# Group normalisation split by channel half, with units, stores and loads in another order

**Profiler page.** How to read it: one execution, slowest core, us unless ns; L and a number is a source line. 1 busy time by engine, 2 the same in 40 slices (tenths; PEclk the granted TensorE clock), 3 DMA queues, 4 the chain that set the end, 5 groups by cost and what they waited for, 6 DMA issues and landing times.

```text
span 1151.5 us, 18956 instructions
## 1 busy us (share of the span) xinstructions
PE 950.2 (83%) x7200; PEld 370.1 (32%) x7200; DVE 919.7 (80%) x1803; ACT 812.5 (71%) x1152; POOL 352.9 (31%) x323
## 2 busy tenths in 40 slices
PE   5689979898888988879798887879888887988870
PEld 4433323333333323323233332323323332332320
DVE  2589878979898887979789797978979897897960
ACT  0148778777777868767686877768677776868780
POOL 3000240514324141512414151341414224141527
PEclk9989999999999999999999999999999999999995
DMA  9480296895959698695959869596995959599438
GB/s 346 173 324 6 66 348 245 277 352 199 378 211 351 224 332 309 212 349 182 367 207 339 320 212 357 193 335 219 329 321 182 370 208 353 210 329 324 186 147 328
DMA packets 57594, 308.63 MB, mean 268 GB/s; under 512 B 6816, under 2 KB 8096, under 8 KB 57248
## 3 DMA queue, kind: packets, MB, share of 16 engines
q1 hardware_dynamic: 57504, 307.42, 73.4%
HBM read 156.40 MB, written 150.99 MB: 267 GB/s over the span
## 4 chain that ended last, share of the span: by engine, by line
DVE 31%; PE 26%; DMA 22%; ACT 10%; issue 6%; POOL 4%; SPq 0%; POOLq 0%; DVEq 0%
DMA out<-ring 13%; DVE ring L864 10%; PE acc_ps L475 9%; DMA ring<-in_x 8%; PE lg_ps L431 6%; DVE Tlow L842 5%; POOL ring L344 4%; DVE T L828 3%; ACT acc_ps L629 3%; ACT junk L607 3%; PE tr_ps L452 3%; PE acc_ps L483 3%; DVE E L794 3%; ACT L592 2%; PE acc_ps L490 2%
## 5 line engine op out<-in xcount | busy, mean ns | idle before, releaser
L629 ACT ACTIVATE acc_ps<-acc_ps,gb,gs 128x1024 f32<-128x1024 f32 (+1 forms) x288 | 335.2, 1164 | 250.4 <-PE acc_ps L483 248.8
L475 PE MATMUL acc_ps<-T,Wt 128*128 128x512 f16 (+1 forms) x1728 | 471.4, 402 | 27.1 <-DVE ring L864 26.4
L344 POOL TENSOR_SCALAR ring<-ring,aff 128x1536 f32<-128x1536 f32 x176 | 288.2, 1648 | 247.8 <-DVE Tlow L842 211.6
L864 DVE SCALAR_TENSOR_TENSOR ring<-acc_ps,ring 128x1024 f32<-128x1024 f32 (+1 forms) x288 | 344.4, 1196 | 14.2 <-PE acc_ps L490 12.8
L607 ACT ACTIVATE junk<-ring 128x1024 bf16<-128x1024 f32 (+1 forms) x288 | 298.5, 1037 | 3.2 <-DVE ring L864 1.3
L475 PEld LDWEIGHTS acc_ps<-T,Wt 128*128 128x128 f16 x1728 | 142.7, 98 | 309.6 <-issue 127.7
L431 PE MATMUL lg_ps<-ring,A 128*32 128x384 f32 x1536 | 157.4, 530 | 73.9 <-DMA ring<-in_x 60.3
L842 DVE COPY Tlow<-T 16x1598 f16<-16x1598 f16 (+5 forms) x288 | 193.1, 671 | 4.3
L483 PE MATMUL acc_ps<-Tlow,Wt 64*128 64x512 f16 x576 | 187.1, 404 | 0.0
L490 PE MATMUL acc_ps<-T,Wt 64*128 64x512 f16 x576 | 182.2, 396 | 3.6 <-ACT acc_ps L629 3.6
L329 POOL TENSOR_TENSOR aff<-gst 128x2 f32<-128x2 f32 x16 | 3.1, 193 | 528.7 <-DVE gst L878 528.7
(11 more groups left out here) (108 smaller groups left out, 552.1 us busy)
## 6 DMA issues: line engine op xcount, KB each, us to landing
ring<-in_x SPq DMA_DIRECT2D x192, 768.0 KB, 7.0
out<-ring SPq DMA_DIRECT2D x176, 768.0 KB, 8.3
out<-staged SPq DMA_DIRECT2D x16, 768.0 KB, 8.7
ring<-in_pos SPq DMA_DIRECT2D x1, 4096.0 KB, 14.4
ring<-in_kwT SPq DMA_DIRECT2D x1, 256.0 KB, 2.8
ring<-in_vwT SPq DMA_DIRECT2D x1, 256.0 KB, 3.0
ring<-in_qw SPq DMA_DIRECT2D x1, 256.0 KB, 3.9
ring<-in_owT SPq DMA_DIRECT2D x1, 256.0 KB, 4.4
```

The source lines that it names most:

```text
L344: nc.gpsimd.tensor_scalar(normalised(j, u), place(j, u), aff[:, 2, h:h + 1], aff[:, 4, h:h + 1], ALU.mult, ALU.add).then_inc(norm_done, 1)
L475: nc.tensor.matmul(acc, Wt[:, h * PASSES + dx, :], T[:, k % 2, 1 + y0:1 + y0 + rows, 1 + x0 + dx:1 + x0 + dx + cols], start=dx == 0 and no ...
L629: return nc.scalar.activation(flat, flat, ACT.Gelu, bias=gb[:, h:h + 1], scale=gs[:, h:h + 1])
L864: nc.vector.scalar_tensor_tensor(out=v, in0=acc.rearrange("p a (y x) -> p (a y) x", x=COLS)[:, 0:TILE_ROWS[k % BLOCKS], :], scalar=1.0, in ...
```

**Timings so far.**

- Time, median of 3 runs: 1155.29 us
- Time of the profiled execution: 1153.55 us
- Its span: 1151.5 us
- TensorE matmul busy: 950.2 us (83%)
- VectorE busy: 919.7 us (80%)
- ScalarE busy: 812.5 us (71%)
- GpSimd busy: 352.9 us (31%)
- Loads and stores, share of 16 DMA engines: 73.4%
- Chain that ended last: VectorE, TensorE, DMA: 31%, 26%, 22%
- GpSimd takes up the statistics of the first image: at 132.46 us
- ... of the fifteenth image: at 1070.29 us
- ... of the last image: at 1122.33 us
- First low-part matmul (L483) of the first image: at 67.2 us
- ... of the last image: at 1064.41 us

**Task.**

```python
xp = x + pos
q = jnp.einsum('bchw,dc->bhwd', xp, q_w) + q_b
k = prototypes[0] @ k_w.T + k_b
v = prototypes[0] @ v_w.T + v_b
attn = jax.nn.softmax(jnp.einsum('bnc,pc->bnp', q, k) * scale, axis=-1)
out = jnp.einsum('bnp,pc->bnc', attn, v)
out = jnp.einsum('bchw,dc->bdhw', out, out_w) + out_b[None, :, None, None]
dw = jax.lax.conv_general_dilated(out, dw_w, padding='SAME', feature_group_count=c, ...)
bn = (dw - bn_mean) * inv + bn_b
out = out + jax.nn.gelu(bn, approximate=False)
y = out + residual
yg = y.reshape(b, G, c // G, h, w)
mu = yg.mean(axis=(2, 3, 4), keepdims=True)
var = yg.var(axis=(2, 3, 4), keepdims=True)
yn = ((yg - mu) * jax.lax.rsqrt(var + EPS)).reshape(b, c, h, w)
return yn * gn_g[None, :, None, None] + gn_b[None, :, None, None]
```

**Patch.** The statistics and the affine terms are computed per channel half. The first half's sums are taken by VectorE in the last block, after the tile at n = 4 (the fifth place) and the square of the last row; TensorE's matmul for them stands in the last place (n = 6), and the means are copied at the end of the block. The second half's follow in the next image's first places, as both halves' did before. GpSimd takes units in the order 0, 2, 1, 3, 4, ..., with units 0 and 2 after the probabilities of the next image's second block and before the second half's statistics; the further units have other waits, 3 and 4 on the first part of the next shift (before: 3 on the second part). In the last image all six units of the first half come first. Stores and loads follow the new order. VectorE's addition to the second logits stands before the fourth copy of turned probabilities instead of behind it, and on TensorE the last turning of a block's probabilities stands behind the second logits. Core of the diff:

```diff
@@ -55,8 +55,9 @@
 T2_FOURTH = (4, 4, 5)
 FIRST_LOGITS = (0, 1, 0)
 STAGED = 1
-LAG = 1
-AFTER_SHIFT, AFTER_PROBS = (3, 9), 6
+NORM_ORDER = (0, 2, 1, 3, 4, 5, 6, 7, 8, 9, 10, 11)
+LAST_ORDER = (0, 2, 4, 6, 8, 10, 1, 3, 5, 7, 9, 11)
+HALF_DONE = (BLOCKS - 1) * TILES + STRIPS + 1
...
@@ -259,39 +260,41 @@
-            def store(i, j, u):
-                until(sp, norm_done, UNITS * (2 * i + j) + u + 1)
-                sp.dma_start(unit(out, 2 * i + j, u), normalised(j, u)).then_inc(stored[j * UNITS + u], 16)
-
-            def reload(i, j, u):
+            def normal(b, u):
+                order = NORM_ORDER if b < B - 1 else LAST_ORDER
+                sp.wait_ge(norm_done, UNITS * b + order.index(u) + 1)
+
+            def store(b, j, u):
+                normal(b, u)
+                sp.dma_start(unit(out, b, u), normalised(j, u)).then_inc(stored[j * UNITS + u], 16)
+
+            def reload(b, j, u):
                 if u == STAGED:
-                    until(sp, norm_done, UNITS * (2 * i + j) + u + 1)
+                    normal(b, u)
                 else:
-                    until(sp, stored[j * UNITS + u], 16 * (i + 1))
-                load(2 * i + j + 2, j, u)
-
-            def store_and_reload(i, j):
-
-                store(i, j, 0)
-                reload(i, j, STAGED)
-                reload(i, j, 0)
-                store(i, j, STAGED)
-                for u in range(2, UNITS):
-                    store(i, j, u)
-                    if u >= 2 + LAG:
-                        reload(i, j, u - LAG)
-                for u in range(UNITS - LAG, UNITS):
-                    reload(i, j, u)
-
-            def store_all(i, j):
-                for u in range(UNITS):
-                    store(i, j, u)
-
-            for i in range(PAIRS - 1):
-                for j in range(2):
-                    store_and_reload(i, j)
-            for j in range(2):
-                store_all(PAIRS - 1, j)
+                    sp.wait_ge(stored[j * UNITS + u], 16 * (b // 2 + 1))
+                load(b + 2, j, u)
+
+            def store_and_reload(b, j):
+
+                store(b, j, 0)
+                store(b, j, 2)
+                reload(b, j, 0)
+                reload(b, j, STAGED)
+                store(b, j, STAGED)
+                reload(b, j, 2)
+                store(b, j, 3)
+                for u in range(4, UNITS):
+                    store(b, j, u)
+                    reload(b, j, u - 1)
+                reload(b, j, UNITS - 1)
+
+            for b in range(B - 2):
+                store_and_reload(b, b % 2)
+            for u in NORM_ORDER:
+                store(B - 2, 0, u)
+            for u in LAST_ORDER:
+                store(B - 1, 1, u)
...
-            def normalise(b, j):
-
-                until(pool, group_copied, b + 1)
-                mean, msq = gst[:, 0, :], gst[:, 1, :]
-
-                def step(inst):
-                    pool.drain()
-
-                step(nc.gpsimd.tensor_tensor(aff[:, 0, :], mean, mean, ALU.mult))
-                step(nc.gpsimd.tensor_tensor(aff[:, 0, :], msq, aff[:, 0, :], ALU.subtract))
-                step(nc.gpsimd.tensor_scalar(aff[:, 0, :], aff[:, 0, :], 0.0, EPS, ALU.max, ALU.add))
-                step(nc.gpsimd.tensor_tensor(aff[:, 1, :], aff[:, 0, :], neghalf[:, :], ALU.pow))
-                step(nc.gpsimd.tensor_tensor(aff[:, 2, :], aff[:, 1, :], par[:, GN_G, :], ALU.mult))
-                step(nc.gpsimd.tensor_tensor(aff[:, 3, :], aff[:, 2, :], mean, ALU.mult))
-                step(nc.gpsimd.tensor_tensor(aff[:, 4, :], par[:, GN_B, :], aff[:, 3, :], ALU.subtract))
-                for u in range(UNITS):
-                    h = SPANS[u][2]
-                    if u in AFTER_SHIFT and b < B - 1:
-                        pool.wait_ge(low_ready, 2 * (BLOCKS * (b + 1) + AFTER_SHIFT.index(u) + 2))
-                    if u == AFTER_PROBS and b < B - 1:
-                        pool.wait_ge(probs_ready, BLOCKS * (b + 2))
-                    if u == STAGED:
-                        until(pool, stored[(1 - j) * UNITS + STAGED], 16 * ((b + 1) // 2))
-                    nc.gpsimd.tensor_scalar(normalised(j, u), place(j, u), aff[:, 2, h:h + 1], aff[:, 4, h:h + 1],
-                                            ALU.mult, ALU.add).then_inc(norm_done, 1)
-
-            for b in range(B):
-                normalise(b, b % 2)
+            def step(inst):
+                pool.drain()
+
+            def statistics(b, h):
+
+                pool.wait_ge(group_copied, HALVES * b + h + 1)
+                mean, msq = gst[:, 0, h:h + 1], gst[:, 1, h:h + 1]
+                step(nc.gpsimd.tensor_tensor(aff[:, 0, h:h + 1], mean, mean, ALU.mult))
+                step(nc.gpsimd.tensor_tensor(aff[:, 0, h:h + 1], msq, aff[:, 0, h:h + 1], ALU.subtract))
+                step(nc.gpsimd.tensor_scalar(aff[:, 0, h:h + 1], aff[:, 0, h:h + 1], 0.0, EPS, ALU.max, ALU.add))
+                step(nc.gpsimd.tensor_tensor(aff[:, 1, h:h + 1], aff[:, 0, h:h + 1], neghalf[:, 0:1], ALU.pow))
+                step(nc.gpsimd.tensor_tensor(aff[:, 2, h:h + 1], aff[:, 1, h:h + 1], par[:, GN_G, h:h + 1], ALU.mult))
+                step(nc.gpsimd.tensor_tensor(aff[:, 3, h:h + 1], aff[:, 2, h:h + 1], mean, ALU.mult))
+                step(nc.gpsimd.tensor_tensor(aff[:, 4, h:h + 1], par[:, GN_B, h:h + 1], aff[:, 3, h:h + 1], ALU.subtract))
+
+            def normalise(b, u):
+
+                j, h = b % 2, SPANS[u][2]
+                if u == STAGED:
+                    until(pool, stored[(1 - j) * UNITS + STAGED], 16 * ((b + 1) // 2))
+                nc.gpsimd.tensor_scalar(normalised(j, u), place(j, u), aff[:, 2, h:h + 1], aff[:, 4, h:h + 1],
+                                        ALU.mult, ALU.add).then_inc(norm_done, 1)
+
+            for b in range(B - 1):
+                t = BLOCKS * (b + 1) + 1
+                statistics(b, 0)
+                pool.wait_ge(probs_ready, t + 1)
+                normalise(b, 0)
+                normalise(b, 2)
+                statistics(b, 1)
+                normalise(b, 1)
+                pool.wait_ge(low_ready, 2 * t + 1)
+                normalise(b, 3)
+                normalise(b, 4)
+                pool.wait_ge(low_ready, 2 * t + 2)
+                normalise(b, 5)
+                normalise(b, 6)
+                pool.wait_ge(probs_ready, t + 2)
+                normalise(b, 7)
+                normalise(b, 8)
+                pool.wait_ge(low_ready, 2 * t + 4)
+                normalise(b, 9)
+                normalise(b, 10)
+                normalise(b, 11)
+            statistics(B - 1, 0)
+            for u in LAST_ORDER[:UNITS // 2]:
+                normalise(B - 1, u)
+            statistics(B - 1, 1)
+            for u in LAST_ORDER[UNITS // 2:]:
+                normalise(B - 1, u)
...
-            def group_means(b):
-
-                until(pe, tot_done, b + 1)
-                nc.tensor.matmul(means_ps, gmat[:, :], tot[:, :, :].rearrange("p a h -> p (a h)"),
+            def group_means(b, h):
+
+                pe.wait_ge(tot_done, HALVES * b + h + 1)
+                nc.tensor.matmul(means_ps[:, HALVES * h:HALVES * (h + 1)], gmat[:, :], tot[:, :, h],
                                  start=True, stop=True).then_inc(group_done, 1)
...
@@ -543,23 +568,26 @@
                         taps(k, n, 0)
                         if n == FIRST_LOGITS[kb]:
                             logits_ahead(0)
+                        taps(k, n, 1)
                         if n == 2 and image_ended:
-                            group_means(2 * i + k // BLOCKS - 1)
-                        taps(k, n, 1)
+                            group_means(2 * i + k // BLOCKS - 1, 1)
                         if n in TURN[kb] and fronted(m):
                             turn_logits(m, TURN[kb].index(n))
                         if n == T2_SECOND[kb]:
                             turn_ahead(1)
-                        if n == T2_FOURTH[kb]:
-                            turn_ahead(3)
                         if n == SECOND_LOGITS[kb]:
                             if kb == BLOCKS - 1:
                                 until(pe, y_done, PASS * i + BEFORE[k] + EDGE + 1)
                             logits_ahead(1)
+                        if n == T2_FOURTH[kb]:
+                            turn_ahead(3)
+                        if kb == BLOCKS - 1 and n == COUNT[kb] - 1:
+                            pe.wait_ge(t2_copied, T2G * min(t + 2, LAST))
+                            group_means(2 * i + k // BLOCKS, 0)
                         finish(i, k, n, at)
                         if n == T2_FIRST[kb]:
                             if image_ended:
-                                until(pe, group_copied, 2 * i + k // BLOCKS)
+                                until(pe, group_copied, HALVES * (2 * i + k // BLOCKS))
                             turn_ahead(0)
                         if n == T2_THIRD[kb]:
                             turn_ahead(2)
@@ -569,7 +597,7 @@
```

(40 more changed lines are left out.)

**After the run.** The edit saved 5.2% of the run time.

The changed kernel takes 1093.72 us (median of 4 runs, 1091.92 to 1094.94) against 1154.22 us for the kernel before: a ratio of 0.9484, 95% interval 0.9437 to 0.9532, so 60.5 us faster. The profiled execution has a span of 1093.2 us, against 1151.5. That is the forecast direction, and more than forecast: 1115 us with a range from 1096.

The account below looks back on a forecast made before the run. The prediction took the loop from one image's statistics to the next logits, and the tail, as the bounds: 35 us from 14 images and 5.5 us from the tail, together 40, so 1155 - 40 = 1115 us, range 1096 to 1140.

Parts of the forecast that it names:

- The path from statistics through stores and loads to the next logits: Middle images: the loop from one image's statistics through normalising, storing and loading to the next logits bounds the time.
- the load wait for 4 us per image: Before the logits: TensorE waits 60.3 us for loads of x, 4 us for each of 15 images.
- 2.5 us net for each of 14 images, 35 us: Middle images: stores and loads move up about 4 us; after costs on VectorE and TensorE, 2.5 us gained per image.
- Units 3 and 4 start 4 us earlier: GpSimd's units after the first shift: start near 1079.4 instead of 1083.32 us, part of moving stores and loads up.
- The tail, 5.5 us: After the last image, DMA engines full: six stores end near 1146 instead of 1151.5 us, 5.5 us gained.
- The other side, 1165 us: Whole kernel: load wait stays, extra costs 15 us less the tail's 5.5, about 1165 us; chance of slower 0.05.

**Why the prediction had the direction and most of the mechanism, but too small a gain.**

The main cause of the measured 60.5 us is that each image's stores, and with them the loads behind them, start about 4.5 us earlier. With separate statistics, GpSimd can normalise two units of the first half without waiting for the second half's means, so the first store is issued 1.7 us after the second half's sums instead of 6.2. Holding that one store until 6.9 us after the sums, with the work of GpSimd and VectorE left as changed, took the kernel to 1160.09 us, against 1089.15 for the changed kernel on the same chip, and TensorE's wait for loads from 10.8 back to 59.9 us. In the change itself TensorE's idle time fell from 201.3 to 140.1 us, 42.7 us of it in that wait, while its matmuls took about as long as before (950.2 and 953.1 us).

Step by step:

- *The path from statistics through stores and loads to the next logits sets an image's period.* Right. With half of each store left out and nothing else changed, the kernel before fell to 1080.05 us, and its period from 66.99 to 61.93 us.
- *Taking the load wait for 4 us per image.* This was TensorE's idle time before the logits, 60.3 us over 15 images. It prices the waiting, but not all that hangs on it. With half of each store left out the period fell by 5.1 us: 3.7 us were TensorE's idle time, and 1.3 us were its own matmuls, which took 787.5 us instead of 806.1 over 14 images, at a granted clock of 1.00 instead of 0.98.
- *2.5 us net for each of 14 images, 35 us.* This is the term that was mis-sized and put the time below my range of 1096 to 1140 us: the period fell by 3.68 us, 51.5 us in all. The 2.5 were those 4 us less a net 1.5 us of costs, and on balance the costs did not come. TensorE was to wait 0.5 us for the first half's sums in the last place. In the trace its matmul for them follows the turning of the logits without a gap in the middle images (a start at 1008.83 us, the work before it ending at about 1009.0). And units 3 and 4 were to slow the second shift. They do, from 1.74 to 2.86 us, and TensorE now waits 16.5 us for it over the kernel, but in exchange the first shift is 1.17 us shorter (3.71 to 2.54) and VectorE's product with the reciprocals, at 1.61 us beside GpSimd's units in the kernel before, is back at 0.74. Between these two engines the change saves 1.17 + 0.87 - 1.12 = 0.9 us per image where I had counted a loss. TensorE's wait for the sum with the first part of the logits (Ls), which VectorE computes behind the first shift, was 11.0 us over 15 images and is gone.
- *Units 3 and 4 start 4 us earlier, and this moves stores and loads up.* Wrong as a lever. With units 3 to 8 released at the old points the kernel took 1084.26 us, no slower than the changed one. With units 3 to 8 released early but the statistics of both halves taken together it took 1148.99 us. It is units 0 and 2 that open the queue. For all places but those of units 1 and 2, as many transfers pass before a load as in the kernel before, so the load moves with the first store: the one into unit 5's place was issued 33.4 us after the sums before and 29.1 us after them in the changed kernel, 29.3 with units 3 to 8 late, and 33.6 with the first store held.
- *The tail, 5.5 us.* Right: from the last sums to the end it was 30.35 us and is 24.75, 5.6 us less. The last image's period also fell by 1.55 us, which I had not counted.
- *The other side, 1165 us with the load wait unchanged.* It did not happen. That the kernel with the first store held took 1160.09 us with a load wait of 59.9 does not confirm its sum, which charged 1 us per image for TensorE's extra wait and VectorE's slower shift. In that run TensorE's idle time was 176.4 us, 24.9 less than in the kernel before; what made it slow was that its matmuls took 987.7 us instead of 950.2, at a granted clock of 0.92 instead of 0.96. With the statistics of both halves taken together the load wait was 55.5 us, and the kernel took 1148.99.

The lower clock is also a part of what holding the first store cost. Against the changed kernel on the same chip the profiled execution is 81.3 us longer: 39.8 us more idle time of TensorE and 41.5 us more in the same matmuls. In that trace the clock stands at the lower of its two levels (1.2 GHz) behind the stretches in which TensorE had been idle most of the time. In the image looked at it fell there twice, in the kernel before once. One edit brought both the idle time and the slower matmuls, so both belong to its price, but why the clock fell twice with nearly the same wait for loads no run shows. With the statistics of both halves taken together it did not: at a mean granted clock of 0.97 and a load wait of 55.5 us the loss was nearly all idle time (190.8 us of it against 136.6 in the changed kernel; matmuls 951.6 against 946.2).

That the new order of work on TensorE and VectorE helps is not shown: with it put back the kernel took 1089.74 us (0.9388 to 0.9542 of the kernel before), although TensorE then waits 18.5 us for copies of turned probabilities and 10.7 us for sums. What stays open is how the 3.7 us per image divide between the wait for loads and VectorE's shorter operations. The run with the first store held shows that without the earlier store the kernel as a whole gains nothing; it does not show that the shorter operations are worth nothing, since TensorE idled less there than in the kernel before and the lower clock took it back. Differences of 5 us between changed kernels are within the spread of their runs.

**What to carry to other kernels.**

Where one queue carries stores and then loads into the freed places, look for the moment at which it starts in each round, and not for the moment of the unit that seems to be waited for: a store opened 4.5 us earlier moved the whole round, and releasing later units earlier moved nothing. A statistic over many parts can be split so that the part finished first feeds the queue while the rest is still summed. To price a transfer wait, shrink the transfers and time the kernel, and compare the busy time of the waiting engine as well as its idle time: TensorE's idle row gave 4.0 us per image where 5.1 were to be had, and 1.3 of these were faster matmuls at a higher granted clock. The same holds for an experiment that brings a wait back: look at the granted clock before the whole loss is put down to the wait.

**What the runs showed of the hardware.**

VectorE's shift copies and its product of two SBUF operands take longer when a GpSimd unit runs beside them. In the kernel before the three copies of a shift take 3.71 us when units run and 1.74 when none does, and the product 1.61 against 0.74:

```profile
887.20 1.61 DVE L794 SCALAR_TENSOR_TENSOR E<-E,qs,rs 96x512 f32<-96x512 f32 x1
...
911.37 0.74 DVE L794 SCALAR_TENSOR_TENSOR E<-E,qs,rs 96x512 f32<-96x512 f32 x1
```

GpSimd's unit pays less, 1.93 instead of 1.62 us. The Trainium skill, page "SBUF — State Buffer", section "Who interferes with whom", says that the port pair shared by these two engines is an exclusive lock, and that a VectorE instruction with two SBUF inputs contends with a GpSimd instruction that reads SBUF. The trace agrees for the product, whose two inputs (E and rs) are both in SBUF: in the image of 933.96 us it starts 1.08 us before the end of the unit beside it and takes 0.87 us longer than alone. The shift copies have one SBUF input each, so that sentence on two inputs does not cover them, but they behave alike. Alone the first copy of a shift takes 0.56 us. The same copy, once in the kernel before and twice in the changed one:

```profile
L842 DVE COPY Tlow<-T x1: 1218/1218/1218, 940.9 to 940.9; 32x1598 f16<-32x1598 f16 x1
L870 DVE COPY Tlow<-T x1: 1360/1360/1360, 961.4 to 961.4; 32x1598 f16<-32x1598 f16 x1
L870 DVE COPY Tlow<-T x1: 1680/1680/1680, 966.0 to 966.0; 32x1598 f16<-32x1598 f16 x1
```

When they start, the unit beside them has 0.8, 0.9 and 1.2 us to go, and they are longer by about 0.7, 0.8 and 1.1 us: nearly what is left of the unit. Additions that read PSUM and SBUF show no such change (1.18 us in both places).

What surprised me is how little this contention decided. With the first store held, VectorE's first shift stays at 2.54 us and the kernel is still slower than the one before. TensorE's granted clock decided more there: a mean of 0.92 against 0.96, and 37.5 us more in its matmuls.
